# Keep-warm matmuls dealt anew over the waits, and two one-row gate products moved ahead of a barrier

### Which function is being tuned?

```python
# every half layer: x = x + f(layernorm(x))
x = x + _L0_attn_ref(_layernorm(x), ...)   # banded softmax attention ("a"), linear attention ("s"), mix, MLP ("n0m")
x = x + _L0_ffn_ref(_layernorm(x), ...)    # 8 experts (norm "n0f")
x = x + _L1_attn_ref(_layernorm(x), ...)   # linear attention ("l", norm "n1")
x = x + _L1_ffn_ref(_layernorm(x), ...)    # 16 experts (norm "n1f")
x = x + _L2_attn_ref(_layernorm(x), ...)   # gated recurrence (norm "n2"):
    # log_i = clip(xn @ Wi.T + bi, -20, 20); log_f = clip(xn @ Wf.T + bf, -20, 20)
    # z = tanh(xn @ Wz.T + bz); o = sigmoid(xn @ Wo.T + bo)
x = x + _L2_ffn_ref(_layernorm(x), ...)    # relu squared, 5 spike steps (norm "n2f")
x = x + _L3_attn_ref(_layernorm(x), ...)   # softmax attention ("f", norm "n3")
x = x + _L3_ffn_ref(_layernorm(x), ...)    # 8 experts and a shared one, own layernorm (norm "n3f")
```

### Which lines change?

The numbers of warm matmuls are changed at five places (last norm "n3f" 9 to 5, start of the first softmax "a.s1" 2 to 4, start of the last softmax "f.s1" 16 to 20, last tile of the last attention "f.ot" 2 to 6, lead of the last softmax 1 to 2 for each unit). New ones stand between the two halves of the transposes of four norms (2), ahead of `turn_max` in the first softmax (2), and ahead of the last gather of both linear attentions (4). The two one-row products that write the gate biases into PSUM (each 64x512, fp32) move from behind the barrier to ahead of it, into other banks; the warm matmuls beside them change banks accordingly.

```diff
--- before.py
+++ after.py
@@ -535,8 +535,8 @@
 
 
 
-        WARM = {"x": 8, "n0m": 7, "n0f": 9, "n1": 13, "n1f": 10, "n2": 9, "last": 6, "n2f": 12, "n3": 12, "n3f": 9, "a.s1": 2, "f.s1": 16,
-                "lead": 1, "s.ot": 4, "l.ot": 4, "f.ot": 2, "l.turn": 8, "g.back": 22, "spk": 2,
+        WARM = {"x": 8, "n0m": 7, "n0f": 9, "n1": 13, "n1f": 10, "n2": 9, "last": 6, "tail": 4, "between": 2, "f.lead": 2, "n2f": 12, "n3": 12, "n3f": 5, "a.s1": 4, "f.s1": 20,
+                "lead": 1, "s.ot": 4, "l.ot": 4, "f.ot": 6, "l.turn": 8, "g.back": 22, "spk": 2,
                 "L3.ct": 1, "L3.weights": 3}
 
         def keep_warm(pe, what, b):
@@ -546,7 +546,7 @@
         def tensor_norm(pe, k, between=None):
             _, nt, results = NORMS[k]
             if k in WARM:
-                keep_warm(pe, k, 3 if k == "n3" else 6)
+                keep_warm(pe, k, {"n3": 3, "n2": 7}.get(k, 6))
             if between:
                 between()
             for s, (src, _, affine) in enumerate(results):
@@ -555,6 +555,8 @@
                     for i, t in enumerate(half_tiles(nt, hf)):
                         last = pe.transpose(PS[:, 2 * s + hf, tile(i)], src[:, t, :], cf("ident"))
                     last.then_inc(S("norm_turned"), 1)
+                    if hf == 0 and k in ("n0f", "n1f", "n2f", "n3"):
+                        keep_warm(pe, "between", 3 if k == "n3" else 6)
 
         def scalar_ready(link, fn):
 
@@ -1076,13 +1078,14 @@
                 if a == "a" and turn == 0:
 
                     pe.wait_ge(S("s.relu"), 2)
+                    keep_warm(pe, "between", 3)
                     turn_max(pe, a, turn)
                 if one in HEADS_COME[a]:
 
                     for stage in HEADS_COME[a][one]:
                         wait_stacked(pe, a, stage)
                 if s < 0:
-                    keep_warm(pe, "lead", 3)
+                    keep_warm(pe, "lead" if a == "a" else "f.lead", 3)
                 if one is not None:
                     score_1(pe, a, one)
                 if a == "a" and one == UNITS - 1:
@@ -1245,6 +1248,7 @@
                     tensor_turn_k(pe, a, 1)
                 if n == 0 and a == "s":
                     tensor_proj(pe, 1)
+            keep_warm(pe, "tail", 0)
             tensor_gather(pe, a, NT - 1)
 
         def tensor_proj(pe, hf):
@@ -1862,7 +1866,7 @@
 
 
         N = 64
-        GATE_BANKS = (2, 3, 7, 0)
+        GATE_BANKS = (3, 6, 7, 0)
         LOG_IN, LOG_KEEP, IN_GATE, KEEP_GATE = (t[0:N, :] for t in (T0, T1, T2, T3))
         STABLE = big[0:N, 0:L + 1]
         Z_IN, Z_OUT = big[0:N, 2 * L:3 * L], big[0:N, 3 * L:4 * L]
@@ -2098,6 +2102,9 @@
                         ready=lambda hf: (hf and keep_warm(pe, "l.ot", 0), wait_ot(pe, "l", hf)), late=(1,))
             tensor_norm(pe, "n1f")
             tensor_experts(pe, "L1")
+            for i, bias in enumerate(("bi", "bf")):
+                pe.matmul(PS[0:N, GATE_BANKS[i], :], row(bias), row_by("ones", NT), start=True, stop=True,
+                          skip_group_check=True)
             keep_warm(pe, "last", 7)
 
         end_phase()
@@ -2285,9 +2292,6 @@
         @block.tensor
         def _(pe):
 
-            for i, bias in enumerate(("bi", "bf")):
-                pe.matmul(PS[0:N, GATE_BANKS[i], :], row(bias), row_by("ones", NT), start=True, stop=True,
-                          skip_group_check=True)
             tensor_norm(pe, "n2")
             wait_norm(pe, "n2", 2)
             for i, m in enumerate(("Wi", "Wf", "Wz", "Wo")):
@@ -2295,7 +2299,7 @@
                           skip_group_check=True).then_inc(S("g.proj"), 1)
             for hf in range(HALVES):
                 tensor_bias(pe, "bp", hf)
-            keep_warm(pe, "g.back", 6)
+            keep_warm(pe, "g.back", 2)
             tensor_back(pe, "g.back", "bp", lambda k, t: OT[0:N, tile(t)], lambda k: w("L2", "Wp"),
                         ready=lambda hf: pe.wait_ge(S("g.h"), hf + 1), early=True)
```

### What did one profiled run look like?

The page is one execution under the profiler, slowest core; times in us unless marked ns, Lnnn a source line. Parts: engine busy times, 40 slices in busy tenths (PEclk is TensorE's granted clock), DMA queues, the critical chain, the costliest instruction groups (busy, mean ns, idle before and its releaser), DMA issues. The chain is left out here.

```text
span 352.1 us, 6279 instructions; the slowest of 8 cores (347.3 to 352.1 us)
## 1 busy us (share of the span) xinstructions
PE 319.2 (91%) x2342; PEld 175.7 (50%) x2342; DVE 206.3 (59%) x610; ACT 145.7 (41%) x284; POOL 87.0 (25%) x155
## 2 busy tenths in 40 slices
PE   5989999989998999798989997899887999899994
PEld 2455666655743433274654332348342455467872
DVE  6658646965354534558958754475865864354243
ACT  6417665331542221264325302235430577447530
POOL 6556657311103000304210101010552214000001
PEclk9969999998999999999999999899999999989999
DMA  7630006990000000070000000000013000000000
GB/s 186 170 85 3 5 5 226 308 349 19 0 0 3 0 0 0 0 305 34 5 0 0 0 2 0 0 1 2 0 44 91 3 4 3 3 0 2 0 0 15
DMA packets 7938, 16.47 MB, mean 47 GB/s; under 512 B 1446, under 2 KB 6166, under 8 KB 7397
## 3 DMA queue, kind: packets, MB, share of 16 engines
q0 software_dynamic: 1776, 11.46, 9.6%
q1 hardware_dynamic: 4611, 3.97, 4.4%
q10 hardware_dynamic: 1522, 0.66, 0.7%
HBM read 13.12 MB, written 0.13 MB: 38 GB/s over the span
## 5 line engine op out<-in xcount | busy, mean ns | idle before, releaser
L544 PE MATMUL PS<-CB 128*128 128x512 bf16 x186 | 52.5, 411 | 2.4 <-DMA QK_A<-PARTS 1.3
L1009 ACT ACTIVATE PR<-PS 128x512 f32<-128x512 f32 x64 | 37.5, 596 | 22.6 <-PE PS L995 15.8
L544 PEld LDWEIGHTS PS<-CB 128*128 128x128 bf16 x186 | 18.8, 103 | 23.6 <-issue 8.6
L529 POOL TENSOR_TENSOR small<-small 128x2 f32<-128x2 f32 (+1 forms) x14 | 9.8, 699 | 72.5 <-DVE small L506 54.8
L939 DVE TENSOR_REDUCE MX<-PS 128x1 f32<-128x512 f32 x32 | 21.1, 688 | 10.5 <-PE PS L916 9.8
L1534 ACT ACTIVATE PR<-PS 128x512 f32<-128x512 f32 x23 | 13.6, 597 | 32.2 <-PE PS L1490 32.1
L932 DVE CUSTOM_DVE_ANT_0 MASKED<-PS,CB 128x256 bf16<-128x256 f32 (+1 forms) x64 | 21.3, 388 | 9.4 <-PE PS L912 5.9
L1668 ACT ACTIVATE PR<-PS,b1g,wall_L 128x256 f32<-128x256 f32 x34 | 16.8, 565 | 9.4 <-DVE PR L1689 8.6
L1689 DVE TENSOR_TENSOR PR<-PR,PS 128x512 f32<-128x512 f32 x17 | 10.9, 684 | 16.3 <-PE PS L1624 16.3
L1630 PE MATMUL PS<-PR,EARLY 128*128 128x256 f32 x68 | 17.5, 390 | 0.0
L1616 PE MATMUL PS<-AT,into_L 128*128 128x256 f32 x68 | 17.1, 383 | 0.0
(11 more groups left out here) (286 smaller groups left out, 643.6 us busy)
## 6 DMA issues: line engine op xcount, KB each, us to landing
into_L<-in_inL POOLq DMA_DIRECT2D x1, 2176.0 KB, 22.5
EARLY<-in_downL POOLq DMA_DIRECT2D x1, 2176.0 KB, 12.0
EARLY<-in_inL POOLq DMA_DIRECT2D x1, 1792.0 KB, 9.0
into_L<-in_inL POOLq DMA_DIRECT2D x1, 1152.0 KB, 14.5
QK_A<-BIG SPq DMA_DIRECT2D x16, 64.0 KB
wall_L<-in_wL SPq DMA_DIRECT2D x1, 905.5 KB, 9.0
EARLY<-in_downL POOLq DMA_DIRECT2D x1, 896.0 KB, 11.9
wall_L<-in_wL POOLq DMA_DIRECT2D x1, 706.0 KB, 5.8
```

Source lines behind the costliest of these rows:

```text
L544: pe.matmul(bank(b), cb("ident"), cb("mask_k"), start=True, stop=True, skip_group_check=True)
L1009: act.activation(PR[:, n % 8, :], bank(3 + n % 2), ACT.Exp, scale=SCALE).then_inc(S(a + ".exp"), 1)
```

### How long did it take before?

| | |
|---|---|
| time, median of 2 runs | 361.37 us |
| the two runs | 355.42 and 367.33 us |
| the profiled execution's own time | 353.9 us |
| its span on the slowest core | 352.1 us (all cores 347.3 to 352.1) |
| TensorE matmul busy | 319.2 us, 91% of the span, 2342 instructions |
| VectorE, ScalarE, GpSimd busy | 206.3, 145.7, 87.0 us |
| warm matmuls (L544) | 186, union of busy time 52.5 us, mean 411 ns |
| one-row gate products (L2289) | 1% of the chain that ended last |
| mean granted TensorE clock, by core | 0.973 to 0.989 |

### What happened to the run time?

Run time went down by 0.87%.

| | before | after |
|---|---|---|
| median | 355.66 us (16 runs) | 353.18 us (17 runs) |
| ratio after to before | | 0.9913, 95% interval 0.9879 to 0.9946 |
| profiled execution, its span | 353.9 us, 352.1 us | 354.09 us, 352.2 us |
| warm matmuls, as recorded on core 4 | 186 | 221 |

A forecast was written before the change was run, and what follows sets the result against it. TensorE, busy for 91% of the span, was taken to set the pace through its clock where the change acts. The terms together took 3.4 us off 355.4 us; the forecast was 352.3 us, range 348.5 to 356.5.

The forecast's parts named there:

- Barrier: At the barrier before the last layer's gates: gate products delay the next phase as much as they spare; 0.5 us off or nothing.
- First softmax: Start of the first attention: four to five more warm matmuls spare the low clock at 22 us, chance one half; 1 us off.
- Tail of the first linear attention: Before the last gather there: four warm matmuls fill a gap and spare the low clock at 80 us; 1.3 us off.
- Last norm: Before the last experts: four moved warm matmuls fit the 1.26 us gap, the clock stays up; about 1.4 us off.
- Doubled lead and matmuls between the halves: Last softmax's lead and between halves of norms: the added warm matmuls cost about 0.8 us.

### Why was the prediction right, and why some of its steps were not?

The forecast was 352.3 us; 353.18 us was measured, 3.1 us off (0.9913, interval 0.9879 to 0.9946). The terms of the forecast add up to 3.4 us off 355.4 us, which is 352.0 us; the last 0.3 us have no term. That the total came so close is in part luck: its terms erred both ways, and about half of the measured gain, the pauses, stood in none of them.

**The main cause of the measured gain** is two things of about equal size. First, the one-row products that write the gate biases moved ahead of the barrier: that alone gave 0.994 of the time before (0.9898 to 0.9983), and in that kernel the stretch from the last write of X to the gates' output fell from a mean of 20.5 to 19.2 us, 18.8 us on six of eight cores, since the clock stays up behind the barrier. Second, four more matmuls in the first softmax: they alone gave 0.995 (0.9896 to 1.0003, so by itself not clear of no gain), and cut the first linear attention from a mean of 24.5 to 23.0 us, because pauses of TensorE in the middle of its products are gone. The 24 pauses of this stretch and the next, over all kernels measured, end 1.27 to 1.81 us after an instruction packet of 16 KB has landed, and with the four matmuls that packet starts earlier, so a late block of instructions is the likely reason. Four matmuls of 32 columns removed the pauses as well (no pause on any of 8 cores); taking the four out of the changed kernel brought the pauses back on 5 of 8. The price is a fall of the clock in the MLP, 1.7 us on 12 of 40 cores with four more matmuls and on none of 24 without.

- *Barrier: the products put off the next phase as much as they spare, then 0.5 us off or nothing.* The first half was right: the phase starts 1.95 us later. The gain behind it was undersized: 3.4 us of the mean, so 1.4 us net. It was sized on the one core in the profile's page, where the warm matmuls were slow and little else (16.4 us there for the part behind the barrier, 13.9 us after, so 0.6 us net); on other cores the transposes and the large gate products behind them were slow as well (17.5 to 19.1 us on five of them for the part behind the barrier).
- *First softmax: the low clock at 22 us is spared with a chance of one half, 1 us off.* The stretch is unchanged in the mean (51.79 and 51.72 us); before, just one of eight cores had that fall. It does count for the slowest core: over the profiles of all eight kernels measured, 8 of 32 cores without the full-size matmuls took over 53.5 us for it, and none of 32 with them. The gain of these four matmuls came elsewhere, from the pauses, which the prediction did not see, though the page's core had one of 0.79 us.
- *Tail of the first linear attention: the stretch at 80 us is spared, 1.3 us off.* This step failed in the kernel measured. The gap did close, but the mix, the stretch that the low clock lengthened, took 0.3 us more in the mean: the clock fell on two of the six cores all the same, both with a pause of 0.48 or 0.97 us in the bias products that now follow. Over all profiles the clock fell there on 7 of 32 cores without the four warm matmuls at the tail and on 3 of 32 with them, each of the three with such a pause. So the step was sized as if every core had the fall, when three of eight had it before, and it left out that a pause can take the place of the gap.
- *Last norm: 1.4 us off.* The mechanism was right and its size right for a core whose clock had fallen (10.39 to 8.86 us), but four of the eight had not fallen there; 0.75 us in the mean. Over all profiles the stretch had the step on 13 of 32 cores without these changes and on none of 32 with them.
- *Doubled lead and matmuls between the halves: 0.8 us on.* Right: with the lead back at one the last softmax took 45.11 instead of 45.80 us, so 0.7 us of it is the lead.
- *Left out.* The experts of layer 0 had a step of 1.2 us on 15 of 32 cores in kernels without the other warm matmuls, on none of 32 with them. Against it, the second linear attention had one of 1.65 us on 4 of 32 without and 17 of 32 with them. Which part trades one for the other was not tried. The step in the MLP was left out too; with the four matmuls of the first softmax that stretch takes 0.5 us more in the mean of 40 cores.

The Trainium skill says in "TensorE: Matmul & The Clock Gate", section "Part 1: The HAM clock gate", that an idle TensorE is throttled to 1.2 GHz and activity releases it to 2.4 GHz. The trace agrees with both levels (nine warm matmuls in 3.80 us and in 2.10 us), and adds that TensorE need not be idle for a fall: it came behind a gap of 1.41 us, and on six of the eight cores before in the midst of one-row products that the profile counts as busy (2.00 to 2.78 us for them instead of 1.90 us).

### What carries over to other kernels?

Read a clock step on every core, not on the one that the page shows: its place differs from core to core and run to run, and a fix is worth its size times the share of cores that have it, plus what it spares the slowest. Matmuls that use one row of the array are better kept from behind a wait: here the clock fell on 24 of 24 cores with 1.9 us of them right behind a gap of 1.41 us, and on 8 of 32 with them ahead of it. And when a few added instructions change a stretch that they don't touch, look for pauses without a releaser: here they were worth 1.5 us of the mean core, and where their instruction packets land can be read from the DMA view.

### What was not expected of the hardware?

- TensorE can pause for 0.33 to 1.52 us between two matmuls that depend on nothing new, on 16 of 24 cores in one stretch, while the DMA share is near 1 (0.92 from 69.5 to 71.0 us, around core 4's pause). The pauses stand at fixed counts of matmuls, 126 apart, and end 1.27 to 1.81 us after an instruction packet has landed. Four more instructions ahead of the stretch, long or short, leave no pause in it on 40 of 40 cores; three of these have one in the next stretch.
- Filled gaps do not remove every fall of the clock; some move. With the fall at the experts gone, the one in the second linear attention came up on half of the cores (17 of 32, against 4 of 32).
- Two of the eight cores of one execution ran their last 40 us at a granted clock of 0.81, beside two of the same die at 1.00 from 316 to 330 us; in the profile with four short matmuls two cores did the same from 316 us on, again beside two of their die at 1.00. The Trainium skill, "TensorE: Matmul & The Clock Gate", section "Part 1: The HAM clock gate", tells of a peak-current limit at 13/16 (0.8125) of the clock for a whole die; the level agrees, the spread over the whole die does not show here.
